# Later passes for the early contractions, GpSimd's additions two banks later, and another cut of the rows into chunks

**Profile.** One profiled execution on the slowest core, in us unless ns is written; L12 is line 12 of the kernel. 1 busy time (PEld: TensorE's weight loads), 2 busy tenths in 40 slices (PEclk: granted clock), 3 DMA queues, 4 the chain that ended last, 5 costly groups with the idle time before them and its releaser, 6 DMA issues.

```text
span 334.9 us, 5088 instructions; the slowest of 8 cores (329.4 to 334.9 us)
## 1 busy us (share of the span) xinstructions
PE 314.6 (94%) x1348; PEld 236.7 (71%) x1348; DVE 269.4 (80%) x654; ACT 256.3 (77%) x928; POOL 223.0 (67%) x220
## 2 busy tenths in 40 slices
PE   8798897999999997999988999999999999999976
PEld 3485675677787775777766767777777677887855
DVE  2438969769879979979897898789978987968881
ACT  1319788389799896789688987998889988947841
POOL 5655678758888889888856889886445454413540
PEclk9969999799999999999999999999999999999997
DMA  7533013040130721500230005002300000000000
GB/s 162 173 118 82 4 34 102 19 118 5 42 96 17 214 83 29 151 3 6 74 105 3 4 17 162 5 4 55 120 2 1 1 2 0 0 2 1 1 0 2
DMA packets 13008, 16.88 MB, mean 50 GB/s; under 512 B 3226, under 2 KB 9481, under 8 KB 12851
## 3 DMA queue, kind: packets, MB, share of 16 engines
q1 hardware_dynamic: 10163, 15.88, 15.8%
q0 software_dynamic: 2816, 0.67, 2.5%
HBM read 15.30 MB, written 1.23 MB: 49 GB/s over the span
## 4 chain that ended last, share of the span: by engine, by line
PE 64%; DVE 14%; ACT 12%; issue 5%; POOL 2%; DMA 2%; DVEq 0%
PE ps L870 17%; PE ps L874 15%; PE ps L871 15%; PE ps L772 9%; ACT ps L560 6%; DVE lanes L685 5%; ACT lanes L560 4%; DVE pair L592 3%; DVE lanes L680 3%; POOL emb L414 2%; PE ps L848 2%; PE ps L817 2%; DMA emb<-table,rows 1%; ACT x1h L492 1%; PE ps L782 1%
## 5 line engine op out<-in xcount | busy, mean ns | idle before, releaser
L870 PE MATMUL ps<-w2h,x1h 128*128 128x512 f32 (+1 forms) x320 | 143.3, 448 | 7.7 <-DVE lanes L680 5.9
L560 ACT ACTIVATE ps<-ps,x 128x128 f32<-128x128 f32 x484 | 133.9, 399 | 15.7 <-PE ps L874 14.7
L874 PE MATMUL ps<-w2h,x1l 128*128 128x512 f32 (+1 forms) x320 | 124.6, 389 | 0.7 <-DVE x1l L623 0.5
L685 DVE SCALAR_TENSOR_TENSOR lanes<-ps,x,lanes 128x128 f32<-128x128 f32 x412 | 115.1, 340 | 12.5 <-PE ps L874 6.9
L871 PE MATMUL ps<-w2l,x1h 128*128 128x512 f32 (+1 forms) x320 | 124.1, 388 | 0.0
L560 ACT ACTIVATE lanes<-ps,x 128x128 f32<-128x128 f32 x352 | 102.9, 423 | 18.4 <-PE ps L874 16.1
L414 POOL DMA_INDIRECT emb<-table,rows x88 | 93.7, 1065 | 26.3 <-issue 13.5
L680 DVE TENSOR_TENSOR lanes<-ps,lanes 128x512 f32<-128x512 f32 x121 | 81.9, 682 | 20.6 <-ACT ps L560 18.0
L444 POOL TENSOR_TENSOR lanes<-lanes 128x512 f32<-128x512 f32 (+2 forms) x93 | 84.3, 907 | 9.0 <-DVE lanes L680 2.5
L434 POOL TENSOR_TENSOR lanes<-lanes 128x512 f32<-128x512 f32 x32 | 43.9, 1373 | 61.8 <-DVE lanes L680 42.4
L870 PEld LDWEIGHTS ps<-w2h,x1h 128*128 128x128 f32 x320 | 60.3, 189 | 32.5 <-DVE lanes L680 10.7
(11 more groups left out here) (54 smaller groups left out, 132.2 us busy)
## 6 DMA issues: line engine op xcount, KB each, us to landing
fac<-fields SPq DMA_DIRECT2D x20, 234.0 KB
fac<-fields SPq DMA_DIRECT2D x20, 175.5 KB
w2x<-w SPq DMA_DIRECT2D x3, 512.0 KB, 5.4
mlps<-mlp SPq DMA_DIRECT2D x1, 1410.0 KB
emb<-table,rows POOLq DMA_INDIRECT x88, 3.4
fields<-emb SPq DMA_DIRECT2D x12, 53.6 KB
fac<-fields SPq DMA_DIRECT2D x5, 117.0 KB
w2x<-w SPq DMA_DIRECT2D x1, 580.5 KB
```

The source lines that it names most:

```text
L560: scale = act.activation(to[:, at], bank[:, at], ACT.Copy, scale=x0[:, t, m:m + 1])
L685: fma = dve.scalar_tensor_tensor(out=to[:, at], in0=bank_at(t, n)[:, at], scalar=x0[:, t, m:m + 1], in1=to[:, at], op0=ALU.mult, op1=ALU.add)
L870: pe.matmul(dst, hi, w2h[:, w], start=True, stop=False)
L874: pe.matmul(dst, lo, w2h[:, w], start=False, stop=True).then_inc(bank_full, 1)
```

**Old kernel.**

| what | before |
|---|---|
| time, median of 3 | 334.37 us (333.37 to 334.61) |
| time of the profiled execution | 336.83 us |
| its span, slowest core (core 7) | 334.9 us |
| spans of the eight cores | 329.4 to 334.9 us |
| mean granted TensorE clock of the cores | 0.979 to 0.995 |
| PE busy (TensorE) | 314.6 us, 94% |
| DVE busy (VectorE) | 269.4 us, 80% |
| ACT busy (ScalarE) | 256.3 us, 77% |
| POOL busy (GpSimd) | 223.0 us, 67% |

**Computes.**

```python
e = jnp.stack([tbl_f[ids[:, f]] for f in range(39)], axis=1)      # B, 39, 16 float32

def _cin_layer(x0, xk, W, b):
    out = jnp.einsum('bhd,bmd,shm->bsd', xk, x0, W) + b[None, :, None]
    return jax.nn.relu(out)
x1 = _cin_layer(e, e, W1, b1)          # W1 128 x 39 x 39
x2 = _cin_layer(e, x1, W2, b2)         # W2 128 x 128 x 39
z = jnp.concatenate([x1.sum(axis=-1), x2.sum(axis=-1)], axis=-1)
h = jnp.concatenate([z, dense_ctx], axis=1)
h = jnp.maximum(h @ W_top1 + b_top1, 0.0)
h = jnp.maximum(h @ W_top2 + b_top2, 0.0)
y = h @ W_top3
```

**Patch.** Chunks 4 to 9 had 24, 24, 32, 32, 32, 32 rows; chunks 4 to 9 now have 16 and five times 32 (chunks 0 to 3 stay at 16, 16, 24, 24), and the halves begin with chunk 5 instead of chunk 4. While chunks 0 to 4 run, the contractions of the next chunk, and the split of its first layer behind them, follow a timetable of their own that begins later (LATE_PE) than that of the multiplications (LATE); the latter changes by two banks for chunks 1, 3 and 4. GpSimd's four additions of a tile stand at banks 2, 4, 6, 8 of the next one, not 0, 2, 4, 6. One gather fewer stands ahead of GpSimd's wait for the first chunk's sum, and three of the first tiles' numbers of gathers change by one or none.

```diff
-WHOLE = 4
+WHOLE = 5
-CHUNK_ROWS = [2 * TR] * 2 + [3 * TR] * 4 + [4 * TR] * 4
+CHUNK_ROWS = [2 * TR] * 2 + [3 * TR] * 2 + [2 * TR] + [4 * TR] * 5
-AT_PICKS = (2, 3, 4, 5)
-FIRST_PACE = (4, 5, 4, 4, 4, 4, 4, 4, 4, 4, 4)
+AT_PICKS = (2, 3, 4)
+FIRST_PACE = (5, 5, 5, 4, 4, 4, 4, 4, 4, 4, 4)
 PACE = 3
-POOL_AT = (0, 2, 4, 6)
+POOL_AT = (2, 4, 6, 8)
-LATE = {0: 8, 1: 10, 2: 10, 3: 6, 4: 2}
+LATE = {0: 8, 1: 8, 2: 10, 3: 8, 4: 4}
+LATE_PE = {0: 11, 1: 13, 2: 14, 3: 12, 4: 6}
...
-    def at(k):
-        late = LATE.get(q, 0)
+    def at(k, from_slot=LATE):
+        late = from_slot.get(q, 0)
         slot = late + (slots - late) * k // STEPS
         return TILE0[q] + slot // NB, slot % NB
...
             plan("multiply", *at(EDGE_STEPS * e), (q + 1, e))
-            plan("contract", *at(EDGE_STEPS * e + CONTRACT_AT), (q + 1, e))
+            plan("contract", *at(EDGE_STEPS * e + CONTRACT_AT, LATE_PE), (q + 1, e))
...
-        plan("relu_x1", *at(RELU_AT), q + 1)
-        plan("split_x1", *at(RELU_AT + 1), q + 1)
+        plan("relu_x1", *at(RELU_AT, LATE_PE), q + 1)
+        plan("split_x1", *at(RELU_AT + 1, LATE_PE), q + 1)
```

**Estimate beforehand.** The prediction took TensorE, busy for 94% of the span, to bound the kernel. Its terms, 0.2 - 2.3 - 0.7 + 0.7 - 2.0 + 2.3 = -1.8 us, gave 332.5 us, range 329.5 to 336.0.

**Outcome.** Run time went down by 1.0%.

The changed kernel took 331.00 us (329.35 to 331.5, four runs) against 334.39 us; the ratio is 0.9896, interval 0.9856 to 0.9936, so it is faster by 1.0%, or 3.4 us. In a later batch of executions the same kernel took 330.50 us against 333.84 us, ratio 0.9906 (0.9870 to 0.9941).

What follows compares the result with a forecast made beforehand.

Steps and rivals of the forecast that it cites:

- 2.3 us of waits less: TensorE's waits for pairs VectorE had not yet multiplied, while chunks 0 to 2 ran: 2.3 us of 2.6 us taken off.
- 0.7 us more for a split nearer to the next tile: Last contraction and split a bank nearer the next chunk's first tile: waits for the low half (0.5 us) grow 0.7 us.
- The clock: 0.7 us less: Granted clock of 0.85 behind the gap at chunk 2, about 1.5 us: only 0.7 us of it taken off.
- 2.0 us less: TensorE's 4.7 us of later waits for banks: chunk 6's 512 columns multiplied in four tiles, not three, removes perhaps 2.0 us.
- 2.3 us more: Chunk 5's 512 columns must be made in the two tiles of chunk 4: a new jam, charged 2.3 us.
- The change of 256 columns from three passes to one: 0.2 us more: TensorE's contractions: 256 of 4,096 columns go from three fp32r passes to one fp32 pass, 0.2 us more.
- GpSimd's additions only move: GpSimd's additions, moved in the tile: given no term of their own in the sum.

**Why the time fell by 3.4 us, and where the prediction was right or wrong.**

Main cause: in the kernel before, TensorE waited 2.6 us in three gaps, one of them 1.65 us long, for pairs of fields that VectorE had not yet multiplied while chunks 0 and 1 ran (tiles 0 to 3), and behind the longest of them six of eight cores ran 3.4 us at half clock (1.2 instead of 2.4 GHz), which cost each 1.6 us there. The change takes both away. With the new timetables alone, contractions later than their multiplications, the kernel took 330.19 us against 334.05, with no wait for pairs there on any core: the whole gain. The changed kernel needs them too: with the contractions back on the multiplications' timetable it took 333.20 us, and the 2.6 us of waits were back.

- *Tiles 1 to 3: 2.3 us of waits less, 0.7 us more for a split nearer to the next tile.* Right in kind, but the balance was mis-sized, -1.6 us forecast and -2.9 us measured: on cores without a clock stretch tiles 1 to 3 took 33.4 us before and 30.5 us after. All of the 2.6 us of waits for pairs went, not 2.3, and the waits in front of the pass with the low half grew by 0.1 us only up to 75 us (0.7 to 0.8), by 0.6 us over the whole run (0.7 to 1.3).
- *The clock: 0.7 us less.* Near. Over 28 executions of the kernel before and 8 of the changed one, the slowest core's span fell by 3.6 us (332.4 to 328.9), and that of cores with a mean clock of 0.994 or more, which leaves room for one half-speed stretch only, fell by 2.6 us (328.8 to 326.2), so about 1.0 us is the clock's. But the one core that was profiled before at full clock up to the last tile took 295.5 us from the first product to the last, and the cores after took 292.0 us, 3.5 us less, so this split is known to about 1 us only. Over all cores the mean clock rose from 0.988 to 0.992.
- *The new chunks: 2.0 us less, 2.3 us more.* The sum, +0.3 us, missed by 0.6 us: tiles 7 to 15 took 0.3 us less. Its parts were larger, -2.9 us in tiles 13 to 15 and +3.9 us in tiles 10 to 12, partly since the contractions themselves moved there. The reading behind the 2.0 us was wrong too: VectorE was busy throughout 130 to 140 us, and TensorE waited its longest 1.9 us there, while chunk 5's 384 columns were multiplied in tiles 10 to 12, not chunk 6's 512 in tiles 13 to 15, which began at 151 us on that core. Two of VectorE's multiplications in the kernel before (start, length):

```profile
137.55 1.43 DVE L592 TENSOR_TENSOR pair<-fac 117x384 f32<-117x384 f32 x1
...
152.73 0.68 DVE L592 TENSOR_TENSOR pair<-fac 117x512 f32<-117x512 f32 x1
```

  With the chunks alone the kernel took 333.99 us, no change: tiles 7 to 15 took 1.8 us less on a core at full clock, but TensorE waited 3.0 to 3.3 us in the two tiles of chunk 4, and a half-speed stretch of 3.4 us cost single cores 1.1 to 1.7 us each time. With the later contractions the longest wait left in these two tiles is one of 1.3 us for a pair, and no clock stretch stands there. With the later contractions and GpSimd's additions where they were before, tiles 7 to 15 took 84.2 us, 1.9 us less, so the moved additions hide most of what the chunks bring there.
- *The change of 256 columns from three passes to one: 0.2 us more.* No run tells this term apart.
- *"GpSimd's additions only move."* Wrong, the step that failed. Two banks later and nothing else changed, they brought the kernel to 330.42 us against 333.84. Three multiplications of 117 x 384 took 4.43 us beside two additions of GpSimd and 1.48 us away from them. That collision made most of the long gap: with it gone, TensorE waited 0.4 us in place of 1.65 us there, all waits for pairs in tiles 1 to 3 fell from 2.6 to 1.4 us, and no clock stretch followed. In the whole change the move brought nothing, as the later contractions had already closed the gap.

The Trainium skill, "SBUF — State Buffer", section "SBUF: two separate sides", says that a VectorE operation with two SBUF inputs and a GpSimd operation that reads SBUF share a port pair that one of them holds for the whole instruction. The trace agrees: 2.07 us beside an addition, 0.54 us without, for a multiplication with both inputs in SBUF. Over the eight cores of the kernel before, the 92 of this size that ran apart from every addition took 0.54 to 0.58 us; of the 132 that overlapped one, 54 took up to 0.6 us and the others up to 2.4 us. The additions of VectorE that read one input from PSUM took 0.68 us on average in both kernels.

The Trainium skill, "TensorE: Matmul & The Clock Gate", section "What's actually happening", says that the clock is set to half or full by how busy TensorE was recently. The trace agrees in kind: the granted clock was 0.83 to 0.86 over ten microseconds around and behind waits of 1.6 to 3.3 us, and 1.00 in 60 to 70 us once the wait there was gone. Not every core with such a wait lost its clock.

So two parts of the change each take away the early clock stretch and most or all of the long gap, and together they bring no more than one: 330.2 us and 330.4 us alone, 330.5 to 331.0 us together. Only the later contractions remove all waits for pairs there. The later additions remove 1.2 us of them, and that only with the multiplications where they stood: with these two banks earlier and the contractions on the same timetable, 2.6 us were left. With the additions put back in the changed kernel it took 328.58 us, and tiles 7 to 15 took 84.2 us instead of 85.7; that they cost device time beside the timetable is suggested and not settled.

The forecast of 332.5 us, 1.8 us less, had the direction and the place of the gain, but about half of its size. Without the clock's 0.7 us it forecast 1.1 us less, and at full clock a core took 3.5 us less from the first product to the last: 1.3 us were missed in tiles 1 to 3, 0.6 us in tiles 7 to 15 and 0.4 us in tiles 16 to 27, which it did not name; the 0.2 us charged for the 256 columns does not show, and tiles 4 to 6 lost 0.2 us. The device time fell by 3.4 us and not by more, though the clock gained too, as it is that of the slowest core, whose start and end vary: before the first product the profiled cores spent 19.4 to 24.7 us.

**What to carry to other kernels.**

When TensorE waits for a product of VectorE, first look at what the other engine did while that product ran: three instructions that took three times their usual length made most of the gap here, and moving their neighbour on GpSimd or their consumer on TensorE each took it away. Moving product and consumer together by two banks did not. Price a gap of TensorE together with the half-speed stretch that may follow it (1.6 us here behind gaps of 1.65 us), even if only some cores show one, as the slowest of eight cores sets the time. A wait cut into pieces can cost less than the same wait in one: here 3.3 us in one piece was followed by a stretch on three cores of three, 3.0 to 3.2 us in pieces of at most 1.4 us on none of five. Gains of parts that close the same gap do not add.

**What the runs showed that I had not expected.**

- A multiplication of 117 x 384 on VectorE took 0.54 us alone and up to 2.4 us beside an addition of GpSimd (128 x 512), whose own length was 1.3 us.
- Identical waits were followed by a half-speed stretch on some cores only: behind a wait of 1.6 to 1.7 us in tiles 2 and 3, on six of eight cores of the kernel before and on two of eight of the kernel with the chunks alone.
- The chunks alone shortened tiles 7 to 15 by 1.8 us (86.0 to 84.2 us) on a core at full clock, while the kernel's time stayed (333.99 against 334.05 us).
